# Two gathers of a graph kernel: 26 and 52 loop rounds written out as straight programs

### What does this kernel compute?

```python
# L0: every edge brings the projected row of its source, times its weight
x_proj = layernorm(x) @ W.T
out = segment_sum(edge_weight[:, None] * x_proj[src], dst, 6250)
# L1, per head: e = exp(-leaky_relu(s_src[i] + s_dst[j])), then
num     = segment_sum(e[:, None] * h[j], i, 6250)
row_sum = segment_sum(e, i, 6250)
h_prime = num / row_sum[:, None]
```

### What was edited?

`rounds_of` no longer makes a loop. The body is called once for each of the 26 or 52 rounds, with the round number as a plain number. The instructions that do the work, their order on each engine and their waits stay; the register instructions that worked out counts and addresses from i, and the branches, are no longer in the program. The loads of tile numbers stay, since these are data.

```diff
 def rounds_of(engine, body, rounds=ROUNDS):
 
-    body(0, True, False)
-    with engine.Fori(1, rounds - 1) as i:
-        body(i, False, False)
-    body(rounds - 1, False, True)
+    for i in range(rounds):
+        body(i, i == 0, i == rounds - 1)
```

### Where does the old version spend its time?

How to read it: one execution, slowest core, us unless ns; L and a number is a source line. 1 busy time by engine, 2 the same in 40 slices (tenths; PEclk the granted TensorE clock), 3 DMA queues, 4 the chain that set the end, 5 groups by cost and what they waited for, 6 DMA issues and landing times. The chain is left out here.

```text
span 5640.5 us, 119536 instructions
## 1 busy us (share of the span) xinstructions
PE 4070.0 (72%) x18787; PEld 3165.8 (56%) x18788; DVE 4077.9 (72%) x11105; ACT 2733.4 (48%) x7959; POOL 2996.3 (53%) x2875
## 2 busy tenths in 40 slices
PE   0244210999999898975996688888888887359990
PEld 0233210766666666764885566667666665346660
DVE  7999996777777777774446788888888887533338
ACT  6655432333333333332443477777777777313331
POOL 2433433777777777755221477777777775342220
PEclk9755555999999999986998899999999999569995
DMA  4000001433333333333445544444444444533336
GB/s 106 4 17 20 6 0 34 118 115 115 113 113 112 110 112 111 111 106 102 115 116 148 154 123 125 124 123 123 122 124 123 124 124 126 204 114 92 93 92 187
DMA packets 439794, 592.34 MB, mean 105 GB/s; under 512 B 139044, under 2 KB 347864, under 8 KB 439224
## 3 DMA queue, kind: packets, MB, share of 16 engines
q0 software_dynamic: 130320, 358.58, 21.3%
q1 hardware_dynamic: 292280, 210.22, 15.1%
q10 hardware_dynamic: 16976, 21.50, 1.1%
HBM read 495.46 MB, written 97.45 MB: 105 GB/s over the span
## 5 line engine op out<-in xcount | busy, mean ns | idle before, releaser
L2370 POOL DMA_INDIRECT X<-table,g_place x1144 | 1132.1, 990 | 468.1 <-issue 321.8
L1040 POOL DMA_INDIRECT b_rows<-table,b_place x1144 | 1105.1, 966 | 408.1 <-issue 333.6
L2621 PE MATMUL ps<-X 128*128 128x258 f32 x3328 | 890.4, 396 | 200.7 <-ACT X L2547 116.8
L2547 ACT ACTIVATE X<-X,g_e 128x129 f32<-128x129 f32 x3328 | 1025.2, 391 | 0.1
L1195 PE MATMUL ps<-b_rows,b_spot 128*128 128x256 f32 x3328 | 896.5, 394 | 101.2 <-DVE X L1067 91.0
L1067 DVE TENSOR_TENSOR X<-X,ps 128x256 f32 x1664 | 699.6, 420 | 264.2 <-PE ps L1195 110.6
L2621 PEld LDWEIGHTS ps<-X 128*128 128x128 f32 x3328 | 593.3, 192 | 375.9 <-issue 282.0
L2467 DVE TENSOR_TENSOR acc<-acc,ps 128x258 f32 x1664 | 699.8, 421 | 117.4 <-PE ps L2621 54.0
L1195 PEld LDWEIGHTS ps<-b_rows,b_spot 128*128 128x128 f32 x3328 | 609.9, 193 | 302.3 <-issue 229.2
L1889 PE MATMUL ps<-m_W,e_hT 128*128 x2616 | 766.1, 423 | 7.2 <-DVE e_z L1828 6.2
L1132 ACT ACTIVATE b_rows<-ps,first_w 128x256 f32<-128x256 f32 x520 | 245.7, 473 | 938.2 <-PE ps L1175 934.7
(11 more groups left out here) (311 smaller groups left out, 5534.4 us busy)
## 6 DMA issues: line engine op xcount, KB each, us to landing
e_xb<-dram_sent SPq DMA_DIRECT2D x218, 129.0 KB
c_yr<-dram_back SPq DMA_DIRECT2D x98, 256.0 KB, 3.1
b_rows<-table,b_place POOLq DMA_INDIRECT x1144
X<-table,g_place POOLq DMA_INDIRECT x1144
b_near_rows<-near_rows SPq DMA_DIRECT2D x130, 128.0 KB
m_W<-in_L_ffn_w_dram ACTq DMA_DIRECT2D x2, 8192.0 KB
e_last_b<-in_L_ffn_b_dram SPq DMA_DIRECT2D x114, 128.0 KB, 4.6
e_last_b<-in_L_ffn_expert_b_dram SPq DMA_DIRECT2D x104, 128.0 KB, 4.1
```

The lines of the kernel that those rows point to most:

```text
L1040: nc.gpsimd.indirect_dma_start(rows[:, n % SLOTS, k, :], None, dram["table0"][:, :], bass.IndirectOffsetOnAxis(place[:, j, k:k + 1], 0)).t ...
L2370: nc.gpsimd.indirect_dma_start(rows[:, q, k, :], None, dram["table1"][:, :], bass.IndirectOffsetOnAxis(place[:, q, k:k + 1], 0)).then_inc( ...
L2547: made = nc.scalar.activation(rows[:, q, k, h * HW:(h + 1) * HW], rows[:, q, k, h * HW:(h + 1) * HW], ACT.Copy, scale=e_[:, q, k, h:h + 1])
L2621: nc.tensor.matmul(bank[k % MAINS][:, 0:2 * HW], spot[:, q, k, :], rows[:, q, k, 0:2 * HW], start=True, stop=True).then_inc(summed, 1)
```

### How long did it take before?

| what | value |
|---|---|
| median of 3 runs | 5639.15 us (5635.93 to 5641.06) |
| the profiled execution | 5642.2 us, its span 5640.5 us |
| busy over the span: PE, DVE, ACT, POOL | 72%, 72%, 48%, 53% |
| adds of `gather_sum0` (line 1067) | 992.2 to 2477.3 us |
| adds of `gather_heads` (line 2467) | 3186.1 to 4774.8 us |

### What was predicted before the run?

It took GpSimd's DMA pitch to bound the first gather once straight, and two engines together the second. Gains of 34 and 98 us, 132 off the 5639.15 us median, gave 5508 us; range 5478 to 5570 (8 in 10).

### Faster or slower?

Faster: a run takes 2.4% less time than it did.

| | before | after |
|---|---|---|
| median of 4 runs | 5638.88 us (5635.93 to 5641.06) | 5506.27 us (5501.81 to 5509.15) |
| ratio | | 0.9764, 95% interval 0.9748 to 0.9781 |
| adds of the first gather | 1485.1 us | 1449.7 us |
| adds of the second gather | 1588.7 us | 1484.6 us |

What follows compares the result with a forecast made beforehand.

Steps and rivals of the forecast that it cites:

- (a): First gather, round ends: VectorE's jump back goes, 24 times 3.0 us, 72 us on VectorE.
- (b): First gather: register work leaves VectorE's chain, 5.9 us a round; VectorE and TensorE alone would need 48.8 us.
- (c): First gather: GpSimd's DMAs at 1.273 us each hold the last add at 2443, leaving 34 us of 222.
- Second gather, 28.8 us a round: Second gather: rounds fall from 30.76 to 28.8 us, between bounds of 28.0 and 30.76 less 0.3; 98 us.
- Whose register work: Both gathers: register work leaving TensorE, ScalarE, SyncE and GpSimd was given no price of its own.
- Fetches cost nothing: Straight programs: instruction fetches priced at nothing, covered by asking ahead; without cover 1.5 us each.
- 120 packets more: Sign expected in the profile after: some 120 more packets on the instruction queue.
- The clock: Second gather: TensorE's clock drops to 0.50 for 3.4 us behind some round ends; shorter stops should remove part.
- the second gather hardly moves: Rival, chance 0.20: TensorE's own loads and waits set 30.0 us a round in the second gather; 5567 us.
- GpSimd does not bind: Rival, chance 0.04: GpSimd's pitch falls without register work, so the first gather gains 222 us, not 34; 5320 us.
- Stops at fetches: Rival, chance 0.05: each piece of straight code stops VectorE 1.5 us, mainly hurting the second gather; 64 us slower, 5703.
- The FIFO rule: Rival, chance 0.01: without instruction reuse every second-gather jump costs 3 us, saving 138 us more; 5370 us.

Runs made afterwards that it cites:

- the first experiment: Kernel before with only VectorE's program written out in both gathers, the other four engines looping: 5576.72 us, ratio 0.9892.

### Why was the prediction right?

- **The jump (a).** Right in cause and size. With the loop gone the stops are gone, and a longer body brings them to the gather that had none. It is VectorE's program alone that pays for them. The stop of 3.0 us in the earlier trace rows is a fair one: the branch is taken 23 times in that gather, with 3.2 us behind it on the median.
- **VectorE and TensorE alone at 48.8 us a round (b).** Right: 49.0 once GpSimd is relieved. Reading the cost of the changed code off the written-out last round was good to 0.2 us a round.
- **GpSimd's pitch takes the gain back (c).** Right: last DMA 2437.3 (2437 forecast), last add 2443.9 (2443). Of the 222 us that jump and register work were reckoned at, 33 arrived; without the cover (fewer rows) the gather is 212 us shorter. That three different edits (VectorE straight, all straight, two rounds a loop) all end between 2443.9 and 2447.5 is the mark of a bound that none of them touches.
- **Second gather, 28.8 us a round.** The gain was 104 us against 98, but of the two floors behind it one was too high and one too low. VectorE and TensorE alone need 27.6 us a round, not 28.2: the two steps of the earlier trace rows, 14.1 us for the pair in the first round, were 0.3 us too long. GpSimd needs 28.8 and not 28.0, because its pitch is 1.310 us here and not 1.273: the mean DMA instruction takes 1005 ns in this gather (1149.5 us over 1144), 968 in the first. The adds lie between, at some 28.5: the first ten rounds take 27.6 to 29.1 us, near TensorE's and VectorE's pace while GpSimd's lead of a round lasts, and the later ones follow GpSimd. I had carried a pitch from one gather to the other, when the trace before had that of the second's own instructions to be read (990 ns on the mean). The 124.4 us of GpSimd's waiting in the earlier trace rows was misread too: of each of the 254 waits 0.3 us is the pause that stands before every DMA, and only 47 us were waiting; another 58 us stood under "issue". The term of 28.8 was a choice between a floor and a ceiling, not a sum, and that it fell within 0.3 us of the round measured owes something to luck. The forecast's own range doesn't follow from its terms either: 28.0 to 29.4 us a round with 28 to 40 us in the first gather gives 5461 to 5543, not 5474 to 5548. The result lies in both.
- **Whose register work.** The prediction gave that of TensorE no price of its own, as part of the written-out rounds. That was safe for the sum and wrong as a picture, which the expectation of the first experiment then showed: TensorE's is the larger of the two when each is taken out alone (48 us against 28), and the pair gives more than the sum.
- **Fetches cost nothing.** No idle time of VectorE without a cause is over 0.5 us in the first gather, and the straight first gather reached 49.0 us a round. But the 120 packets more that I named miss the count. The queues, whole trace, after (before: q14 186 packets, q8 32):

```profile
q8 instruction: 164, 2.69, 0.2%
q14 instruction: 268, 2.20, 0.1%
```

214 more: 132 on q8, which is TensorE's, and 82 on q14, where the straight first gather needs fewer packets than the loop did (74 from 1200 to 2400 us, for 104). The 16 DMA engines are busy 0.41 to 0.51 of the time in these stretches, and TensorE's matmuls never stand idle without a cause for over 0.3 us, so the error cost nothing that shows.
- **The clock.** Most of the stretches at 0.50 in the second gather went (58.6 us, now 7.9), where the forecast had "a part". What that gave back in time was not taken apart from the rest.

The rivals: "the second gather hardly moves" would have needed TensorE's part to stay; it is what VectorE and ScalarE alone give (30.2 us a round). "GpSimd does not bind" is refuted by its unchanged pitch and by the kernel with fewer rows. Stops at fetches did not appear. The FIFO rule would have needed a jump in the second gather to cost 3 us, and it cost 0.25; with the body twice as long it did cost 3.7. The Trainium skill ("Runtime: NRT & Kernel Launch", Instruction fetch mechanics) says that it is a taken branch to a target outside the present window that waits for a fetch, and this sentence the runs bear out: nothing is fetched at the jump of the body of 260 instructions, and packets and a stop come with those of 423 and 520. On VectorE it ends somewhere between 260 and 423. I had priced the word FIFO instead of the window.

### What carries over to other kernels?

A loop's jump is free or costs 3 to 5 us by whether the body stays on the engine, so look for packets on the instruction queue before writing a loop out, and before unrolling one by two: here twice the body made the kernel 2% slower. Price an edit on one engine by the pace of the engine that does not wait (evenly spaced instructions, holes of one size), and read that pace in the stage where it is used. Where two engines hold each other, thin out both at once: 28 and 48 us apart were 106 together, and there the next engine already stopped the gain.

### What did the runs show of the hardware?

- A body of 260 VectorE instructions moves no instruction packet in 1400 us and jumps in 0.25 us; one of 423 fetches five packets of 8 KB a round and stops for 3.0 us (3.2 on the median); one of some 520 stops for 3.7 us. The packets are VectorE's: with its program alone straight the 104 from 1200 to 2400 us become 47, with the other four straight 131.
- ScalarE does the same. With two rounds to a body in the first gather its body has 366 instructions and its sequencer stops for 2.4 to 3.0 us at a jump; its bodies of 183 and 224 stop for 0.2 on the median. The first two jumps from 1500 us on:

```profile
L946 ACTq COMPARE_BRANCH  x2: 45/45/45, 1608.6 to 1719.3; - x2
L946 ACTq FUSED_REGOPS  x2: 78/78/78, 1611.2 to 1722.4; - x2
```

- VectorE's and ScalarE's programs come by q14 in pieces of 8 KB, TensorE's by q8 in pieces of 16 KB. With TensorE alone straight in the second gather, q8 went from 32 to 112 packets and q14 stayed (187 for 186); with VectorE and ScalarE, q14 rose to 285 and q8 stayed at 32; with VectorE and TensorE they are 252 and 112. The first of these kernels has, whole trace:

```profile
q8 instruction: 112, 1.84, 0.1%
...
q14 instruction: 187, 1.52, 0.1%
```

- TensorE's loop bodies of 388 and 292 instructions, and of twice these, were never fetched anew (q8: 32 to 35 packets in the whole trace of the kernels that loop on TensorE).
- An indirect DMA of 128 rows starts 1.25 to 1.26 us behind the last at best (4293.51, 4294.77 and 4296.02 above), 0.95 busy and 0.30 before the next. The mean is 1.273 in the first gather and 1.310 in the second.
- The long ones go with work of VectorE at the same time. Of the 1144 DMA instructions of the second gather after the change, the 226 that overlap `g_turned_spot` (a comparison of 128 x 1024 values, 0.75 us) by over 0.1 us take 1.18 us on the mean, the other 918 take 0.96. In the first gather it is `b_hot`: 1.06 us for 144, 0.96 for the other 1000. One place, of both engines in order of time:

```profile
4289.12 0.75 DVE L2424 TENSOR_SCALAR g_turned_spot<-g_src_rows,pidx 128x1024 bf16<-128x1024 uint8 x1
...
4289.29 1.39 POOL L2368 DMA_INDIRECT X<-table,g_place  x1 [0.30 <-issue]
```

- The amount of traffic doesn't order the kernels so: the mean instruction takes 997 ns at 126 GB/s (VectorE and ScalarE straight) and 983 at 128 (TensorE alone). That the two instructions hold each other is read from their coincidence in time; no run has moved one away from the other. Since GpSimd bounds both gathers, it would be worth trying.
